# Queries and keys of both attentions of an audio tower: each clip's first token left out, 384 instead of 448 columns

## The chip, the cores and the metric

The kernel runs on one core of a Trainium2 chip. The metric is the device time of one launch in microseconds, the median of three runs. Engines are named as in the profile: PE (TensorE, matmuls), PEld (its weight loads), DVE (VectorE), ACT (ScalarE), POOL (GpSimd), SP (the DMA queue's issuer).

## The reference

64 audio clips of 7 tokens each, 448 tokens of 512 features, pass through an embedding, an attention, a ternary MLP, a second attention with a latent key and rotary parts, and a 4-bit MLP. What the change touches are the scores of the two attentions, over 16 heads of 128 features:

```python
# attention 0
k = jnp.einsum('ihd,bpd->biph', W_K, x)
q = jnp.einsum('ihd,bpd->biph', W_Q, x)
scores = jnp.einsum('biph,biqh->biqp', k, q)
mask = jnp.tril(jnp.ones((pos, pos), dtype=x.dtype))
masked = scores * mask - jnp.float32(10000000000.0) * (1.0 - mask)
attn = jax.nn.softmax(masked / jnp.sqrt(jnp.float32(d_head)), axis=-1)
...
# attention 1
kv = _rmsnorm(k_pass_lat, kv_a_ln_w) @ kv_b_proj_w.T
...
k = jnp.concatenate([k_pass, k_rot], axis=-1)
scores = jnp.einsum('bhqd,bhkd->bhqk', q, k) * scaling
scores = jnp.where(causal[None, None], scores, NEG)
probs = jax.nn.softmax(scores.astype(jnp.float32), axis=-1).astype(q.dtype)
```

A softmax over a clip's keys stays the same when one number is added to all logits of a query. So the score of a query with the clip's first key may be taken off all its scores, which is the same as using each key's difference to the first key; the first key then is zero. And the first query of a clip sees only itself, so its probability is 1 whatever its query is.

## The kernel before

The 448 tokens are four tiles of 112 (16 clips). Inside `xT` (the normalised tokens, features on the partitions, four blocks of 128 features) a tile takes 128 slots, in four groups of 28 tokens and 4 empty slots; `spread` picks the tokens out of the slots, `dense` reads the packed form. All matmuls of the attentions are in f32.

One head of attention 0 on PE, in this order (function `head` of the tensor block): `queries` (4 matmuls of 448 columns, from `xT` by the weights in `wring`, into PSUM bank `bq`), `keys` (4 of 448, into `bk`), `weigh_values` of the head before (4 of 112), `values` (16 of 128, into `bv`), the scores (4 of 112, into `bs`), `project` of the head before (4 of 448, into `acc`). In attention 1 the queries are the same, the keys are one matmul from `latT` by `wring`, the values are 4 from `latT`, and every second head begins with `rotary` (4 matmuls of 448 columns by `wrope`, for the head and the next) and has 16 records of `rotary_scores`.

ACT moves each result out of PSUM in the order `qrT` (rotary), `qT`, `kT`, `zT`, `vv`; it also runs the exponential between two parts of the softmax, and in attention 0 the absolute values and signs of the ternary weights, in attention 1 the decoded weights of the last MLP. DVE runs the softmax of a head as twelve small operations from `smM` (the scores times a mask) to `smT` (the probabilities, ready for PE), and between two heads the scale sums and rounding of the ternary weights (`group_sums`, `nearest`) or the 4-bit `decode`. POOL finishes the ternary weights and computes the roots of the norms (`root`).

The first head is written out by hand. For each tile, `by_tile` turns the normalised tile (4 transposes), waits for ACT's copy into `xT`, and runs the first head's keys, queries and values of that tile alone, 112 columns wide. Then 16 transposes of `hidden` load the residual into `acc`, and the loop over heads begins. The order of each queue is the order of the code; semaphores count the steps. A DMA queue (SP) loads `wring`, `woring` and the MLP's weights one head ahead.

Lines of the profile: L1307 `queries` and `keys` (one helper, `over_features`), L1325 `rotary`, L1362 the keys of attention 1, L1319 and L1374 the values, L1385 the scores, L1261 `weigh_values`, L1271 `project`, L1230 and L1279 transposes; ACT L618 `qT`, L620 `kT`, L625 `vv`, L727 `latT`, L580 `xT`, L569 the normalised tile; DVE L866 `smM`, L868 the sum over a clip's keys, L885 `smT`, L1078 a step of `decode`; POOL L438 `root`.

## Time and profile before

| | |
|---|---|
| median of 3 runs | 651.1 us (650.89 to 653.58) |
| the profiled execution | 652.36 us |
| its span, first to last instruction | 650.6 us |
| mean granted clock of PE | 0.992 |
| busy: PE, PEld, DVE, ACT, POOL | 97%, 69%, 72%, 43%, 32% |
| attention 0, heads 1 to 15 | about 58 to 274 us |
| attention 1, heads 0 to 15 | about 390 to 570 us |

A row of the timeline gives start, duration, engine, line, operation, the tile written and the tiles read, shapes and the count of merged records; in brackets the idle time of the engine ahead of it and what ended it. An f32 matmul leaves two records, each with its own weight load. A matmul's record is longer than the step from one to the next, as matmuls overlap.

### The profile page before, as it was taken

The numbers are of one execution on the slowest core, as the hardware profiler recorded it, in microseconds if no ns is written. First come the engines' busy times: TensorE is split into PE (matmuls) and PEld (weight loads), VectorE is DVE, ScalarE is ACT, GpSimd is POOL, SyncE is SP. The second block draws the span as 40 slices with busy tenths as digits, with TensorE's granted clock in tenths as the row PEclk, the third lists the DMA queues.
The fourth block names the chain that finished last, engine by engine and source line by source line (L and its number), as shares of the span: only waits on it lengthen the run. The fifth ranks groups of instructions, "written<-read, shape, count | busy, mean of one in ns | idle before, by whom it ended". The sixth has DMA issues, their size and how long they took to land. (4 is left out here: it accounts for less than half of the span.)

```text
span 650.6 us, 9722 instructions
## 1 busy us (share of the span) xinstructions
PE 630.6 (97%) x3134; PEld 446.9 (69%) x3134; DVE 468.7 (72%) x855; ACT 279.8 (43%) x463; POOL 207.7 (32%) x170
## 2 busy tenths in 40 slices
PE   7999999999999999999999999999999999999994
PEld 3458776666677766678888796665655656658883
DVE  4975977777777677567655646668668669888996
ACT  1345444455444444463443233333323333466783
POOL 2110454333444443327644330000000000016995
PEclk8999999999999999989999999999999999999998
DMA  8922755556665553000410003344334325000001
GB/s 255 335 100 87 291 191 199 197 191 237 218 252 189 188 210 139 18 0 1 126 38 0 1 1 95 108 109 130 106 90 141 111 76 158 21 1 1 1 3 56
DMA packets 26122, 76.00 MB, mean 117 GB/s; under 512 B 7041, under 2 KB 7041, under 8 KB 26097
## 3 DMA queue, kind: packets, MB, share of 16 engines
q1 hardware_dynamic: 26096, 75.69, 35.3%
q8 instruction: 13, 0.21, 0.1%
q14 instruction: 13, 0.10, 0.0%
HBM read 74.66 MB, written 1.02 MB: 116 GB/s over the span
## 5 line engine op out<-in xcount | busy, mean ns | idle before, releaser
L1307 PE MATMUL bank<-xT,wring 128*128 128x448 f32 (+1 forms) x456 | 152.8, 484 | 0.6 <-ACT xT L580 0.6
L1307 PEld LDWEIGHTS bank<-xT,wring 128*128 128x128 f32 x456 | 79.8, 190 | 67.0 <-issue 66.2
L438 POOL TENSOR_TENSOR rstd<-mv,half 112x1 f32<-112x1 f32 x32 | 17.6, 549 | 251.4 <-DVE mv L802 240.1
L1271 PE MATMUL acc<-zT,woring 128*128 128x448 f32 x240 | 95.6, 541 | 0.0
L454 POOL TENSOR_TENSOR regB<-regB 128x1536 bf16<-128x1536 bf16 (+1 forms) x18 | 49.8, 2768 | 133.1 <-DVE regB L915 133.1
L866 DVE TENSOR_TENSOR smM<-bank,causal 128x448 f32<-128x448 f32 x32 | 20.0, 625 | 74.6 <-PE bank L1385 74.4
L1271 PEld LDWEIGHTS acc<-zT,woring 128*128 128x128 f32 x240 | 43.3, 190 | 33.4 <-issue 33.4
L1319 PE MATMUL bank<-wring,xT 128*128 128x128 f32 x512 | 60.5, 275 | 0.0
L1319 PEld LDWEIGHTS bank<-wring,xT 128*128 128x128 f32 x512 | 58.7, 192 | 0.0
L455 POOL TENSOR_TENSOR regA<-regB 128x1536 bf16 (+2 forms) x18 | 50.7, 2819 | 2.8 <-POOL regB L454 2.2
L631 ACT ACTIVATE sm<-sm 128x28 f32<-128x28 f32 x32 | 7.2, 226 | 91.8 <-DVE sm L873 91.8
L1440 PE MATMUL bank<-xThi,tring 128*128 128x448 f32 x120 | 43.8, 365 | 0.0
L1440 PE MATMUL bank<-xTlo,tring 128*128 128x448 f32 x120 | 43.8, 365 | 0.0
L1261 PEld LDWEIGHTS bank<-smT,vv 128*128 128x128 f32 x256 | 32.2, 191 | 15.8 <-ACT qT L618 8.8
L625 ACT ACTIVATE vv<-bank 128x512 f32<-128x512 f32 x32 | 19.1, 597 | 51.4 <-PE bank L1319 45.6
L507 POOL TENSOR_TENSOR regB<-regB 128x448 f32<-128x448 f32 x33 | 37.0, 1155 | 0.0
L1261 PE MATMUL bank<-smT,vv 128*128 128x112 f32 x256 | 35.0, 280 | 0.9 <-issue 0.9
L1385 PE MATMUL bank<-kT,qT 128*128 128x112 f32 x256 | 34.2, 277 | 0.0
L1563 PE MATMUL bank<-xThi,gu_w 128*128 128x448 f32 x86 | 32.9, 382 | 1.0 <-ACT regB L755 0.8
L893 DVE TENSOR_REDUCE gsum<-dq 128x24 f32<-128x1536 bf16 x16 | 27.9, 1746 | 6.0 <-ACT dq L542 6.0
L618 ACT ACTIVATE qT<-bank 128x448 f32<-128x448 f32 x32 | 17.1, 534 | 35.2 <-PE bank L1307 35.2
L1385 PEld LDWEIGHTS bank<-kT,qT 128*128 128x128 f32 x256 | 31.1, 192 | 0.9
(187 smaller groups left out, 1222.5 us busy)
## 6 DMA issues: line engine op xcount, KB each, us to landing
wring<-wqkv SPq DMA_DIRECT2D x16, 768.0 KB, 5.2
regB<-wf SPq DMA_DIRECT2D x16, 768.0 KB, 6.7
wg<-wg SPq DMA_DIRECT2D x16, 768.0 KB, 8.0
regB<-words SPq DMA_DIRECT2D x128, 66.0 KB, 2.2
woring<-wo SPq DMA_DIRECT2D x32, 256.0 KB, 2.7
wring<-wq SPq DMA_DIRECT2D x16, 384.0 KB, 3.2
krT<-scales SPq DMA_DIRECT2D x16, 192.0 KB, 3.3
regB<-scales SPq DMA_DIRECT2D x16, 192.0 KB, 3.3
```

The lines of the kernel that those rows point to most:

```text
L454: link(nc.gpsimd.tensor_tensor(qr[:, cc], absw[s][:, cc], qd[:, cc], ALU.add))
L455: nc.gpsimd.tensor_tensor(wtern[:, bass.ds(j * 1536 + 512 * c, 512 * n)], qr[:, cc], sgnw[s][:, cc], ALU.mult).then_inc(tern_ready, n)
L507: nc.gpsimd.tensor_tensor(yT[:, o, :], yT[:, o, :], down[:, o, :], ALU.add).then_inc(y_added[o], 1)
L866: link(nc.vector.tensor_tensor(smM[:], score_bank[n][s][:, 0:NT].rearrange("p (t c) -> p t c", t=TILES), causal[:].unsqueeze(1).to_broadca ...
L893: nc.vector.tensor_reduce(gsum[:], absg[s].rearrange("p (c i) -> p c i", i=QG), AX.X, ALU.add).then_inc(gsum_ready, 1)
L1261: last = mm(b[:, tok(t)], vv[s][:, t, :], smT[:, t, :], start=True, stop=True)
L1271: last = mm(acc[o][:, 0:NT], woring[s][:, o * P:(o + 1) * P], zT[:], start=False, stop=at(j, HEADS - 2))
L1307: last = mm(dense(dst, tiles), w[:, at + k * P:at + (k + 1) * P], (spread, dense)[n](xT[:, k, :], tiles), start=(k == 0), stop=(k == KD - 1))
L1319: last = mm(bv[:, t * DH:(t + 1) * DH], xT[:, k, slots(t)], w[:, 1024 + k * P:1024 + (k + 1) * P], start=(k == 0), stop=(k == KD - 1))
L1385: last = mm(score_bank[n][s][:, tok(t)], qT[:, slots(t)], kT[:, tok(t)], start=(n == 0), stop=(n == 0 or t == TILES - 1))
L1440: last = mm(bank[2 * s + c][:, 0:NT], tring[s][:, 512 * c + k * P:512 * c + (k + 1) * P], xs[:, k, :], start=(k == 0 and i == 0), stop=(k ...
L1563: last = mm(bank[r % 4][:, 0:NT], gu_w[:, g, c * F1 + j * P:c * F1 + (j + 1) * P], xs[:, g, :], start=(i == 0), stop=(i == 1))
```

## The change

`x_step` holds, for each of the 384 tokens that are not the first of their clip, the difference of its `xT` column to the clip's first (`lat_step` the same for `latT`). Keys are computed from these, 384 columns at once and also in the first head, where they no longer go tile by tile; they are evicted into `kT` at the places of the later tokens, and the first token's place stays zero. Queries and rotary queries are computed for the later tokens only: PE streams `xT` through `later`, which leaves out one column of seven, writes 384 packed columns into PSUM, and ACT writes them into the later tokens' places of `qT` and `qrT`. POOL zeroes those three buffers once; so that they stay zero, the MLP's `silu` and `ssq` buffers move to others. DVE makes the two difference tensors, `x_step` in the room of `xTlo`.

```diff
+CPG = GT // SEQ
+LT = CPT * (SEQ - 1)
+NL = TILES * LT
...
+        x_step = nc.alloc_sbuf_tensor_at("x_step", [P, KD, NL], F32, offset=lo_at)
+        lat_step = x_step[:, 0, :]
...
-        silu = [qT[:, 0:NT], kT[:]]
+        silu = [x_[:].rearrange("p t c -> p (t c)") for x_ in (smM, smT)]
...
-        ssq = qrT[:, 0:NT]
+        ssq = krT[:, 0, :]
...
+        def clips(x):
+            return x.rearrange("p g (b j) -> p g b j", j=SEQ)
+        def later(x):
+            return clips(x)[:, :, :, 1:SEQ]
+        def packed(x, tiles=slice(0, TILES)):
+            return x[:, tiles.start * LT:tiles.stop * LT].rearrange("p (g b j) -> p g b j", b=CPG, j=SEQ - 1)
+        def steps_of(x):
+            return later(x), clips(x)[:, :, :, 0:1].to_broadcast([P, x.shape[1], CPG, SEQ - 1])
...
-                    sp.wait_ge(A[0]["v_done"], j - 1)
+                    sp.wait_ge(A[0]["s_done"], j - 1)
                 sp.dma_start(wring[s][:], wqkv0[j]).then_inc(A[0][f"w_in{s}"], 16)
...
-            for t in range(TILES):
+            root(0)
+            for x_ in qT, kT, qrT:
+                last = nc.gpsimd.memset(x_[:], 0.0)
+            last.then_inc(zeroed, 1)
+            for t in range(1, TILES):
                 root(t)
...
-                        nc.scalar.activation(spread(qrT), dense(bv), ACT.Copy).then_inc(rope_used, 1)
+                        nc.scalar.activation(later(spread(qrT)), packed(bv), ACT.Copy).then_inc(rope_used, 1)
+                    if n == 0 and first(j):
+                        act.wait_ge(zeroed, 1)
                     act.wait_ge(a["q_done"], j + 1)
-                    nc.scalar.activation(spread(qT), dense(bq), ACT.Copy).then_inc(a["q_used"], 1)
+                    nc.scalar.activation(later(spread(qT)), packed(bq), ACT.Copy).then_inc(a["q_used"], 1)
                     act.wait_ge(a["k_done"], j + 1)
-                    nc.scalar.activation(kT[:], key_bank[n][s][:, 0:NT], ACT.Copy).then_inc(a["k_used"], 1)
+                    nc.scalar.activation(later(dense(kT)), packed(key_bank[n][s]), ACT.Copy).then_inc(a["k_used"], 1)
...
+            dve.wait_ge(xT_ready, TILES)
+            nc.vector.tensor_tensor(x_step[:].rearrange("p k (g b j) -> p (k g) b j", b=CPG, j=SEQ - 1),
+                                    *steps_of(xT[:].rearrange("p k (g c) -> p (k g) c", c=GP)[:, :, 0:GT]),
+                                    ALU.subtract).then_inc(x_step_ready, 1)
             group_sums(0, 0)
             over_blocks(dve, HEADS, head0, steps)
...
+            dve.wait_ge(latT_ready, 1)
+            nc.vector.tensor_tensor(packed(lat_step), *steps_of(spread(latT)),
+                                    ALU.subtract).then_inc(lat_step_ready, 1)
             decode(0, 0, 0)
...
-            def over_features(n, dst, w, at, tiles):
+            def queries(n, w, tiles):
                 for k in range(KD):
-                    last = mm(dense(dst, tiles), w[:, at + k * P:at + (k + 1) * P], (spread, dense)[n](xT[:, k, :], tiles),
+                    last = mm(packed(bq, tiles), w[:, k * P:(k + 1) * P], later((spread, dense)[n](xT[:, k, :], tiles)),
                               start=(k == 0), stop=(k == KD - 1))
                 return last
...
-            def keys(w, tiles):
-                return over_features(0, bk, w, 512, tiles)
+            def keys(w):
+                for k in range(KD):
+                    last = mm(bk[:, 0:NL], w[:, 512 + k * P:512 + (k + 1) * P], x_step[:, k, :],
+                              start=(k == 0), stop=(k == KD - 1))
+                return last
...
-                    last = mm(dense(bv, tiles), wrope[:, k, :], dense(xT[:, k, :], tiles), start=(k == 0),
+                    last = mm(packed(bv, tiles), wrope[:, k, :], later(dense(xT[:, k, :], tiles)), start=(k == 0),
...
-                        mm(dense(key_bank[1][s]), w[:, 512:640], spread(latT), start=True,
+                        mm(key_bank[1][s][:, 0:NL], w[:, 512:640], lat_step, start=True,
...
-            by_tile(0, first_keys, first_queries_values)
+            by_tile(0, first_queries0, first_values)
```

`first_queries0` and `first_values` are the first head's queries and values of one tile. In the first head of attention 0, PE waits for `x_step_ready` ahead of `keys`; ahead of attention 1 it waits for `lat_step_ready` behind `latT_ready`.

What moves on PE is the first head of attention 0. Its rows before, from the second tile's transposes to the first scores (`acc<-ident,xhat` are transposes of a tile, `bank<-xT,wring` keys or queries, `bank<-wring,xT` values, `bank<-kT,qT` the scores):

```order
L1230 MATMUL acc<-ident,xhat 128x112 x4
L1307 MATMUL bank<-xT,wring 128x112 x4
L1230 MATMUL acc<-ident,xhat 128x112 x4
L1307 MATMUL bank<-xT,wring 128x112 x4
L1319 MATMUL bank<-wring,xT 128x128 x4
L1307 MATMUL bank<-xT,wring 128x112 x4
...
L1307 MATMUL bank<-xT,wring 128x112 x8
L1319 MATMUL bank<-wring,xT 128x128 x4
L1279 MATMUL acc<-ident,hidden 128x112 x16
L1385 MATMUL bank<-kT,qT 128x112 x4
```

PE at the same place in the changed kernel:

```order
L1266 MATMUL acc<-ident,xhat 128x112 x4
L1342 MATMUL bank<-xT,wring 128x96 x4
L1266 MATMUL acc<-ident,xhat 128x112 x4
L1354 MATMUL bank<-wring,xT 128x128 x4
L1342 MATMUL bank<-xT,wring 128x96 x4
...
L1342 MATMUL bank<-xT,wring 128x96 x4
L1354 MATMUL bank<-wring,xT 128x128 x4
L1315 MATMUL acc<-ident,hidden 128x112 x16
L1348 MATMUL bank<-x_step,wring 128x384 x4
L1422 MATMUL bank<-kT,qT 128x112 x4
```

Per tile one group of four matmuls is gone, and four wide ones stand between the transposes of `hidden` and the scores.

On DVE, between the last embedded tile and the first head's softmax, before:

```order
L848 TENSOR_SCALAR nmean<-mv 112x1
L893 TENSOR_REDUCE gsum<-dq 128x24 [waits absg_ready]
L899 TENSOR_SCALAR gscale<-gsum 128x24 [waits gsum_ready]
L893 TENSOR_REDUCE gsum<-dq 128x24 [waits absg_ready,gscale_ready]
L899 TENSOR_SCALAR gscale<-gsum 128x24 [waits gsum_ready]
```

DVE at the same place in the changed kernel, with one operation named `x_step`:

```order
L877 TENSOR_SCALAR nmean<-mv 112x1
L954 TENSOR_TENSOR x_step<-xT 128x1536 [waits xT_ready]
L922 TENSOR_REDUCE gsum<-dq 128x24 [waits absg_ready]
L928 TENSOR_SCALAR gscale<-gsum 128x24 [waits gsum_ready]
L922 TENSOR_REDUCE gsum<-dq 128x24 [waits absg_ready,gscale_ready]
```

The sums of the weights' scales now stand behind one operation more, which waits for the last tile of `xT`.

## Rows read from the trace of the kernel before

**Rows 1.** The page, busy us (share of the span), count of records by engine.

```profile
PE 630.6 (97%) x3134; PEld 446.9 (69%) x3134; DVE 468.7 (72%) x855; ACT 279.8 (43%) x463; POOL 207.7 (32%) x170
```

**Rows 2.** Groups by shape, PE, 57 to 277 us: busy us, mean ns | idle.

```profile
L1307 PE MATMUL bank<-xT,wring 128*128 128x448 f32 x240 | 92.7, 539 | 0.0
```

**Rows 3.** The same view, 389 to 572 us (attention 1).

```profile
L1307 PE MATMUL bank<-xT,wring 128*128 128x448 f32 x120 | 47.6, 539 | 0.0
L1325 PE MATMUL bank<-xT,wrope 128*128 128x448 f32 x56 | 22.2, 539 | 0.0
```

**Rows 4.** Timeline of a head of attention 0.

```profile
101.11 6.18 PE L1307 MATMUL bank<-xT,wring 128*128 128x448 f32 x16
...
107.13 1.04 PE L1261 MATMUL bank<-smT,vv 128*128 128x112 f32 x8
...
112.67 0.62 DVE L866 TENSOR_TENSOR smM<-bank,causal 128x448 f32<-128x448 f32 x1 [2.57 <-PE bank L1385]
```

**Rows 5.** Groups by shape, PE, whole span.

```profile
L1307 PE MATMUL bank<-xT,wring 128*128 128x112 f32 x96 | 12.6, 276 | 0.6 <-ACT xT L580 0.6
```

**Rows 6.** Timeline, start of attention 1.

```profile
387.39 0.63 ACT L727 ACTIVATE latT<-bank,cols_s 128x448 f32<-128x448 f32 x1 [0.18 <-PE bank L1540]
...
389.62 0.93 PE L1362 MATMUL bank<-latT,wring 128*128 128x448 f32 x2
...
393.43 3.19 PE L1307 MATMUL bank<-xT,wring 128*128 128x448 f32 x8
...
398.25 1.12 PE L1261 MATMUL bank<-smT,vv 128*128 128x112 f32 x8 [0.88 <-issue]
```

**Rows 7.** Timeline of an odd head of attention 1.

```profile
444.36 0.91 PE L1362 MATMUL bank<-latT,wring 128*128 128x448 f32 x2
...
444.56 0.54 ACT L618 ACTIVATE qT<-bank 128x448 f32<-128x448 f32 x1 [2.42 <-PE bank L1307]
445.16 0.97 PEld L1261 LDWEIGHTS bank<-smT,vv 128*128 128x128 f32 x8 [0.60 <-ACT qT L618]
```

**Rows 8.** Groups by shape, ACT, whole span.

```profile
L625 ACT ACTIVATE vv<-bank 128x512 f32<-128x512 f32 x32 | 19.1, 597 | 51.4 <-PE bank L1319 45.6 <-PE bank L1374 5.8
...
L620 ACT ACTIVATE kT<-bank 128x448 f32<-128x448 f32 x32 | 17.4, 543 | 31.8 <-PE bank L1307 27.0 <-PE bank L1362 4.8
```

**Rows 9.** Timeline, start of attention 0.

```profile
49.14 0.81 ACT L569 ACTIVATE xhat<-hidden,nmr,rstd 112x512 f32<-112x512 f32 x1
...
50.66 0.55 PE L1230 MATMUL acc<-ident,xhat 112*128 112x112 f32 x4
...
51.25 0.54 ACT L580 ACTIVATE xT<-acc 128x448 f32<-128x448 f32 x1 [1.29 <-PE acc L1230]
...
55.53 1.70 PE L1279 MATMUL acc<-ident,hidden 112*128 112x112 f32 x16
...
57.06 1.06 PE L1385 MATMUL bank<-kT,qT 128*128 128x112 f32 x8
...
62.05 0.62 DVE L885 TENSOR_TENSOR smT<-smQ,clip 128x448 f32<-128x448 f32 x1
...
63.99 1.04 PE L1261 MATMUL bank<-smT,vv 128*128 128x112 f32 x8
```

**Rows 10.** Timeline, the scores of head 15 of attention 1.

```profile
565.54 0.62 DVE L866 TENSOR_TENSOR smM<-bank,causal 128x448 f32<-128x448 f32 x1 [0.19 <-PE bank L1385]
```

**Rows 11.** Timeline, POOL at the second root of the startup.

```profile
9.49 0.55 POOL L438 TENSOR_TENSOR rstd<-mv,half 112x1 f32<-112x1 f32 x1 [2.66 <-DVE mv L802]
```

**Rows 12.** Groups by shape, DVE, whole span.

```profile
L868 DVE TENSOR_REDUCE sm<-smM 128x28 f32<-128x448 f32 x32 | 30.8, 961 | 1.1
```

**Rows 13.** Stretches: length, busy us (records) of PE, PEld, DVE, ACT, POOL, PEclk, DMA.

```profile
8.00:12.00 4.00, 2.13 (x11) 1.31 (x12) 3.27 (x9) 1.45 (x4) 0.55 (x1) 0.97 1.01 371
12.00:16.00 4.00, 4.00 (x7) 1.43 (x6) 0.00 (x0) 0.00 (x0) 0.00 (x0) 0.61 1.03 254
...
575.00:577.00 2.00, 1.30 (x7) 0.43 (x5) 1.86 (x7) 1.48 (x3) 0.92 (x2) 1.00 0.00 0
```

More of the change, by code:

```diff
@@ L166, in audio_tower @@
         xThi = sb("xThi", [P, KD, NT], F32R)
+        lo_at = (nc.sbuf_base + 31) // 32 * 32
         xTlo = sb("xTlo", [P, KD, NT], F32R)
+        x_step = nc.alloc_sbuf_tensor_at("x_step", [P, KD, NL], F32, offset=lo_at)
+        lat_step = x_step[:, 0, :]
         wring = [sb(f"wring{s}", [P, 1536], F32) for s in range(2)]
@@ L222, in audio_tower @@
         zeros_ready, const_ready = sem("zeros_ready"), sem("const_ready")
+        zeroed, x_step_ready, lat_step_ready = sem("zeroed"), sem("x_step_ready"), sem("lat_step_ready")
         var_ready, rstd_ready, xhat_ready = sem("var_ready"), sem("rstd_ready"), sem("xhat_ready")
@@ L421, in _ @@
                                          channel_multiplier=-1))
-            for x_ in qT, qrT, latT:
-                nc.gpsimd.memset(x_[:].rearrange("p (g c) -> p g c", c=GP)[:, :, GT:GP], 0.0)
+            nc.gpsimd.memset(latT[:].rearrange("p (g c) -> p g c", c=GP)[:, :, GT:GP], 0.0)
             for k in range(KD):
@@ L1302, in project_last @@
                    stop=True).then_inc(acc_done, 1)
-            def over_features(n, dst, w, at, tiles):
+            def queries(n, w, tiles):
                 for k in range(KD):
-                    last = mm(dense(dst, tiles), w[:, at + k * P:at + (k + 1) * P], (spread, dense)[n](xT[:, k, :], tiles),
+                    last = mm(packed(bq, tiles), w[:, k * P:(k + 1) * P], later((spread, dense)[n](xT[:, k, :], tiles)),
                               start=(k == 0), stop=(k == KD - 1))
                 return last
-            def queries(n, w, tiles):
-                return over_features(n, bq, w, 0, tiles)
-            def keys(w, tiles):
-                return over_features(0, bk, w, 512, tiles)
+            def keys(w):
[3 more added lines that the diff above has]
+                return last
             def values(w, t):
@@ L1352, in phase @@
                         pe.wait_ge(a["k_used"], j)
-                    if n == 0 and not first(j):
-                        keys(w, ALL_TILES).then_inc(a["k_done"], 1)
+                    if n == 0:
+                        if first(j):
+                            pe.wait_ge(x_step_ready, 1)
+                        keys(w).then_inc(a["k_done"], 1)
                     if n == 1:
@@ L1400, in attention, with first_queries0, first_values @@
                         heads_back(n, t + 2)
-            def first_keys(t):
+            def first_queries0(t):
                 if t == 0:
                     pe.wait_ge(A[0]["w_in0"], 16)
-                last = keys(wring[0], only(t))
+                last = queries(0, wring[0], only(t))
                 if t == TILES - 1:
-                    last.then_inc(A[0]["k_done"], 1)
-            def first_queries_values(t):
-                for done, ins in (("q_done", queries(0, wring[0], only(t))), ("v_done", values(wring[0], t))):
-                    if t == TILES - 1:
-                        ins.then_inc(A[0][done], 1)
-            by_tile(0, first_keys, first_queries_values)
+                    last.then_inc(A[0]["q_done"], 1)
+            def first_values(t):
+                last = values(wring[0], t)
+                if t == TILES - 1:
+                    last.then_inc(A[0]["v_done"], 1)
+            by_tile(0, first_queries0, first_values)
             hidden_over(0)
@@ L1545, in _ @@
             pe.wait_ge(latT_ready, 1)
+            pe.wait_ge(lat_step_ready, 1)
             attention(1)
```

## The prediction, made before the changed kernel ran

> **What bounds the kernel now.** The page's list of busy times comes first: PE is busy for 97% of the span and no other engine comes near it [rows 1]. That alone proves little, since the share is an average, so the two attentions are read one by one. The groups by shape show that in attention 0 the 448-column matmuls on `wring` make 240 records [rows 2], and in attention 1 there are 120 more, with 56 on `wrope` [rows 3]. One f32 matmul leaves two records, so these are 120, 60 and 28 instructions; with the one key matmul of each head of attention 1, 224 in all. A mean of 539 ns is one record's latency; what counts is the pace. In a head of attention 0, 16 such records run from 101.11 to 107.13 us, which is 6.02 / 16 = 0.376 us a record [rows 4], or 0.84 ns a column. The 112-column matmuls of the first heads take 12.6 / 96 = 0.131 us a record [rows 5], more than their columns would need (112 x 0.84 = 94 ns): the weight load sets that pace, so short matmuls gain nothing from fewer columns. In both attentions the waiting stands on the other engines: DVE waits 2.57 us for a head's scores [rows 4]. So in the middle of both attentions PE's instruction stream is the bound, and a column removed there is time removed, unless a wait takes its place.
>
> **The change, part by part.** A 448-column instruction becomes one of 384: its records step by 384 x 0.84 = 0.322 us, and the instruction takes 2 x 64 x 0.84 ns = 0.107 us less.
>
> *Attention 0, heads 1 to 15.* 15 x 8 = 120 instructions x 0.107 = **12.8 us**. Behind them stands ACT's eviction of the queries, which four key matmuls still cover, and DVE's softmax, whose slack of 2.57 us a head shrinks by 0.86 and stays positive. All of it counts.
>
> *Attention 1, queries.* Heads 2 to 15: 14 x 4 x 0.107 = **6.0 us**. Head 1 is different: there PE already stood still, waiting for the probabilities of head 0, which came at 398.25, 4.82 us after the scores ended at 393.43 [rows 6]. That chain is DVE's and ACT's and keeps its length. Four queries and one key of 384 columns need 10 records x 0.322 = 3.2 us of those 4.82, so the gain of head 1 becomes idle time: 0.
>
> *Rotary queries.* 7 x 4 x 0.107 = **3.0 us**; the ones of the first pair are 112 columns wide and gain nothing.
>
> *Attention 1, keys.* The one key matmul of a head covers the eviction of the queries. It starts at 444.36, the eviction runs from 444.56 for 0.54 us, and PE's next weight load waits for its end, until 445.16 [rows 7]. From start to that load are 0.80 us, of which PE works 0.75. With 384 columns PE works 0.64, but the load still waits for the eviction. How much shorter is that? 448 elements take 543 ns and 512 take 597 [rows 8], 0.84 ns an element, so 64 fewer save 0.054 us. Head 0 gains the full 0.107, heads 2 to 15 gain 0.054 each: **0.9 us** instead of 1.6.
>
> *The start of attention 0.* Before, the first head's keys, queries and values are spread over the four tiles. Now a tile has queries and values only; the keys stand behind the 16 transposes of `hidden`, as 8 records. Two costs come. First, seven groups of 8 records, 0.89 us each (the transposes and five groups take from 50.66 to 55.53), stood ahead of the last tile's transposes at 50.66; now there are five, so PE would be there at 48.9, but must wait for the last normalised tile, which ACT finishes at 49.14 + 0.81 = 49.95 [rows 9]. Second, nothing stands between the keys and the scores, so the eviction of the keys is bare. From 50.0: transposes 0.42, values, queries and values 0.89 each, `hidden` 57.06 - 55.53 = 1.53, which is 54.6; keys 8 x 0.322 = 2.57, to 57.2; eviction, with the latencies seen around 444.56, 0.2 + 0.49 + 0.06 [rows 7], to 57.97. Before, the scores started at 57.06 [rows 9]. Loss: **0.9 us**. `x_step` itself is hidden: the last eviction of `xT` ended at 51.79 before, and 1536 elements at the 0.62 us per 448 of a broadcast product [rows 9] are 2.1 us, done by 53.9, ahead of 54.6; if it took twice as long, 1.4 us would show. DVE's group sums are queued behind it, and they only feed a DMA that the ternary code needs after the first softmax. The next wait, the first probabilities, had 63.99 - 62.67 = 1.32 us of slack [rows 9]; head 1's 8 shorter instructions use up 0.86 of it, and 0.4 is left.
>
> *Start of attention 1.* `lat_step` follows `latT`, evicted at 387.39 + 0.63 = 388.02; at most 0.62 us on DVE brings it to 388.7, and PE reaches the first key at 389.62 [rows 6]. It costs 0. If it were not covered it could cost its own 0.6. Decode is queued behind it and has until the first scores at 393.43.
>
> *The end of attention 1.* In head 15, DVE decodes before the softmax and waited only 0.19 us for the scores [rows 10]. PE now comes 0.48 us earlier than that (4 x 0.107 and 0.054), DVE does not; 0.48 - 0.19 = **0.3 us** of head 15's gain is given back, as the exponentials gate what follows. In the other odd heads the same lateness has some 9 us to vanish in.
>
> *Startup.* POOL zeroes `qT`, `kT` and `qrT` whole, between its first and second root. It sat idle there for 2.66 us [rows 11], which holds three fills. SP's wait for `s_done` in place of `v_done` stands behind one for `o_done`, which comes later still. Both cost 0; the `silu` and `ssq` buffers cost 0 too.
>
> Sum: 12.8 + 6.0 + 3.0 + 0.9 - 0.9 - 0.3 = **21.5 us**. The profiled execution took 652.36 us, so it would take 630.9. That execution is 1.26 us over the median of 651.1; on the median the forecast is **629.6 us**.
>
> **A price that the trace leaves open.** Queries and rotary now stream `xT` in runs of six columns with one left out, 64 gaps an instruction. The nearest row from below: attention 0 streams in runs of 28 with four left out and attention 1 streams densely, and both read 539 ns [rows 2, 3]: a gap costs nothing. From above: DVE's sum over a clip, where every element lies seven from the last, takes 961 ns for 448 elements where the product over as many takes 0.62 us [rows 4, 12], about half an element for each jump. If a gap cost g columns, 148 instructions x 64 x g x 1.68 ns = 15.9 g us would be lost. I take g = 0, since the TensorE rows are the nearer ones: the same engine, the same operand.
>
> The Trainium skill ("Advanced Engine Details and Errata", SBUF Cachelines) speaks against this edit: it says that reads want at least two hits on one 16-byte line. By that rule some of these runs would touch a line for a single f32; at one lost column for each of two such lines in four runs, the sum would be 21.5 - 8.0 = 13.5 us and the time 637.6. Rows 2 and 3 don't contradict it, as their runs fill whole lines.
>
> **The rivals.**
> 1. *The new idle time lowers the clock.* From 8 to 12 us PE stood still for 1.87 of 4 us, and its granted clock, 0.97 there, was 0.61 from 12 to 16, a mixture of 2.4 and 1.2 GHz; from 575 to 577, with 0.70 of 2 us idle, it stayed full [rows 13]. The new gaps are 1.05 us near 49 and 1.6 us before 398, the second nearly as long as the idle time ahead of that drop. A drop like it loses 4 x (0.03 + 0.39) = 1.7 us. One gives 631.3, two give 633.0. Chance 0.18.
> 2. *Evictions with gaps are slow.* ACT now writes runs of six. If that doubled its 0.54 us, attention 1's wait for the queries [rows 7] would grow by 0.49 us in 15 heads: 7.4 us, and 637. Against it: `qT`, written in runs of 28, takes 0.54 as `kT` does, which is written whole [rows 7, 8]. Chance 0.05.
> 3. *Gaps cost a part of a column*, g = 0.5, the price of DVE's row: 8.0 us less gained, 637.6. For it speaks only that row, another engine's. Chance 0.06. The rule of the skill quoted above comes to the same time.
> 4. *The other side: each run of six is streamed as eight columns*, g = 2. Then 31.8 us are lost against 21.5 gained: **661.4 us**, slower. It decides at g = 1.35 (21.5 / 15.9), and no row shows TensorE paying anything for a gap. Chance 0.04.
> 5. *The change doesn't do what it says*: something other than columns sets the pace of the wide matmuls, and the time stays. The step from 0.131 to 0.376 us between 112 and 448 columns speaks against it [rows 4, 5]. Chance 0.02.
>
> **How the numbers follow.** The forecast has the remaining 0.65. Faster by over 0.5% (3.3 us, about what a measurement of this kernel can tell from no change) are the forecast and rivals 1 to 3: 0.94; within it rival 5: 0.02; slower rival 4: 0.04. Low end: all 224 instructions gain 0.107 us and the start costs nothing, 24.0 us, so 627.1. High end: two drops of the clock and gaps at g = 0.2 (3 us), so 636.0. Rivals 2 to 5, 0.17, lie outside.
>
> **What would show it.** Right: 384-column records every 0.322 us in both attentions; heads of attention 0 shorter by 0.86 us; in attention 1 PE's load of the probabilities still waiting for `qT`; in head 1 a longer wait for the probabilities; DVE no longer waiting for head 15's scores; the first scores 0.9 us later. Wrong: a pace that stays near 0.376, ACT evictions over 0.6 us, a slice with half clock near 50 or 398, or PE waiting for `x_step`.

## The result, and the profile after

The changed kernel takes 632.2 us (median of four runs, 631.2 to 635.6), beside 651.0 us for the kernel before in the same session: a ratio of 0.971, 95% interval 0.969 to 0.974. That is 18.8 us less. The forecast was 21.5 us less and 629.6 us; its range, 627.1 to 636.0, holds the result. The profiled execution took 632.36 us with a span of 630.6. PE is still the busy engine; compare [rows 1]:

```profile
PE 605.8 (96%) x3110; PEld 443.0 (70%) x3110; DVE 472.8 (75%) x857; ACT 276.0 (44%) x463; POOL 209.2 (33%) x171
```

The pace is what the prediction took it to be. In the groups by shape (line, names, shapes, count, then busy us and mean ns of one record) the queries' records and the keys' are equally long:

```profile
L1342 PE MATMUL bank<-xT,wring 128*128 128x384 f32 x240 | 82.3, 485 | 0.0
...
L1348 PE MATMUL bank<-x_step,wring 128*128 128x384 f32 x128 | 43.9, 486 | 0.0
```

The queries (L1342) read `xT` in runs of six with gaps, the keys (L1348) read `x_step` without a gap: 485 and 486 ns, where 448 columns took 539 [rows 2]. Eight records of either kind follow each other in 2.58 us, 0.322 us each (in one head the queries start at 102.53, the keys at 105.11 and the weighing at 107.69). So a gap costs TensorE nothing here. The first head's queries, 96 columns instead of 112, kept their 0.131 us a record (32 records, 4.2 us): short matmuls gained nothing, as foreseen. ACT now writes both `qT` and `kT` in runs of six with gaps, and its evictions became shorter instead of longer:

```profile
L649 ACT ACTIVATE kT<-bank 128x384 f32<-128x384 f32 x32 | 15.7, 491 | 21.4 <-PE bank L1348 17.5 <-PE bank L1399 3.8
L647 ACT ACTIVATE qT<-bank 128x384 f32<-128x384 f32 x32 | 15.4, 482 | 28.8 <-PE bank L1342 28.8
```

From 543 ns for 448 columns, 64 fewer at the 0.84 ns an element of [rows 8] make 489 as an estimate without any cost of gaps; 491 and 482 were measured.

Where the span's 20.0 us come from is read off a few marks of the timeline: the first transposes of attention 0 on PE, and the first record of the scores of each head. From one mark to the next:

| stretch | before, us | after, us | gain | forecast |
|---|---|---|---|---|
| start to first transposes of attention 0 | 42.26 | 43.55 | -1.29 | 0 |
| to the first scores (head 0) | 14.80 | 15.84 | -1.04 | -0.9 |
| head 0's scores to head 2's | 25.77 | 25.72 | 0.05 | 1.71 |
| head 2's scores to head 15's, 13 heads | 186.94 | 175.84 | 11.10 | 11.1 |
| to attention 1's first scores | 122.68 | 120.88 | 1.80 | 0.1 |
| attention 1, head 0's scores to head 15's | 171.94 | 162.25 | 9.69 | 9.8 |
| to the end | 86.21 | 86.56 | -0.35 | -0.3 |

Thirteen heads of attention 0 take 13.53 us each instead of 14.38, which is within a hundredth of 8 x 0.107 less, and a pair of heads of attention 1 takes 22.08 instead of 23.47. Two rows missed, the first and the third. Within the third, head 1's step shrank as foreseen, from 11.39 to 10.59 us, but head 2's grew from 14.38 to 15.13. The 1.80 us of the fifth is not the change's: in the profile before, the first 224-column matmuls of the MLP ran at a granted clock of 0.60 (285 to 289 us), in the one after at 1.00. Over the 13 profiled executions of this study that stretch took 120.88 to 121.28 us where the clock stayed at 1.00 there, and 122.35 to 122.79 where it fell. The changed kernel itself lies at both ends, 120.88 here and 122.54 in its later profile.

What PE waited for, in us in total, times, and the longest:

```profile
PE bank L1236 <- DVE regA L834: 2.4, 1, 2.4
...
PE bank L1297 <- issue: 1.4, 1, 1.4
...
PE bank L1297 <- ACT qT L647: 1.3, 1, 1.3
...
PE acc L1266 <- ACT xhat L596: 0.9, 1, 0.9
...
PE bank L1422 <- ACT kT L649: 0.7, 1, 0.7
```

The wait for `xhat`, the last normalised tile, the forecast counted, and the one for `kT` is the bare eviction of the keys. The one marked issue is head 1 of attention 1, where PE waits for the first probabilities: 0.88 us before [rows 6], longer now, as foreseen, and from head 0's scores to head 1's it takes 7.66 us in both kernels. The one for `qT` is new. The one for `regA` is the startup, 1.1 us before. In the timeline of the startup (start, duration, engine, line, operation, tiles, shapes) the fills of POOL lie beside three tiny operations of DVE:

```profile
6.48 1.79 DVE L840 TENSOR_SCALAR unseen<-seen 128x7 f32<-128x7 f32 x1
...
6.56 1.72 DVE L841 TENSOR_SCALAR unseen<-seen 128x7 f32<-128x7 f32 x1
6.63 1.65 DVE L843 TENSOR_SCALAR shift<-shift 128x1 int32<-128x1 int32 x1
6.85 0.52 POOL L467 MEMSET qT<- 128x512 f32 x1
...
7.31 0.47 POOL L467 MEMSET kT<- 128x448 f32 x1
...
7.73 0.52 POOL L467 MEMSET qrT<- 128x512 f32 x1
8.33 0.81 DVE L834 TENSOR_SCALAR regA<-regA,mv,rstd 112x1024 f32<-112x1024 f32 x1
...
9.29 0.96 PE L1236 MATMUL bank<-ident,regA 112*128 112x112 f32 x8 [2.41 <-DVE regA L834]
...
12.08 4.43 PE L1249 MATMUL acc<-regA 128*112 128x512 f32 x6 [1.83 <-ACT regA L582]
```

Seven columns on DVE take 1.79 us, where the same operation took 0.17 before, and all three end near 8.28, as POOL's last fill does (7.73 + 0.52 = 8.25). Behind them in DVE's queue stands the first tile's normalisation (L834), at 8.33 us instead of 6.94; PE's first transposes wait for it, and the first embedding matmul starts at 12.08 instead of 10.72. The prediction looked for idle time on POOL [rows 11] and not at what POOL's work does to its neighbour. The Trainium skill ("SBUF — State Buffer", SBUF: two separate sides) says that DVE, in some of its operations, and GpSimd use a shared pair of SBUF ports, which the one that starts first holds for its whole instruction while the other fully blocks. That all three operations end within 0.03 us of the last fill agrees with it; but by their rows the first of them began 0.37 us ahead of the first fill, so the rows don't show which of the two took the ports first.

The new wait, for `qT`, is in head 2 of attention 0:

```profile
72.16 3.09 POOL L482 TENSOR_TENSOR regA<-regB 128x1536 bf16<-128x1536 bf16 x1
...
73.74 1.55 DVE L899 TENSOR_TENSOR sm<-sm,unseen 128x28 f32<-128x28 f32 x1
...
75.76 0.23 ACT L660 ACTIVATE sm<-sm 128x28 f32<-128x28 f32 x1 [4.99 <-DVE sm L902]
75.90 1.47 ACT L560 ACTIVATE regB<-regB 128x1536 bf16<-128x1536 f32 x1
...
76.46 2.74 PE L1348 MATMUL bank<-x_step,wring 128*128 128x384 f32 x8
...
77.27 1.47 ACT L561 ACTIVATE regB<-regB 128x1536 bf16<-128x1536 f32 x1
...
78.64 1.47 ACT L569 ACTIVATE dq<-wg 128x1536 bf16<-128x1536 f32 x1
...
80.02 0.47 ACT L647 ACTIVATE qT<-bank 128x384 f32<-128x384 f32 x1
...
80.54 1.15 PE L1297 MATMUL bank<-smT,vv 128*128 128x112 f32 x8 [1.33 <-ACT qT L647]
```

POOL's second ternary product runs from 72.16 to 75.25, and DVE's subtraction on 28 columns, 0.19 us in a quiet head, takes 1.55 us and ends with it. So the exponential (L660) comes late, and ACT, which goes in order, then has signs, absolute values and the group's absolute values of the ternary weights to do, three times 1.47 us, before it evicts the queries at 80.02. PE has done its keys by 79.2 and waits 1.33 us. The same block stood in the profile before, where PE's own work only just covered it:

```profile
77.63 0.52 ACT L618 ACTIVATE qT<-bank 128x448 f32<-128x448 f32 x1
...
78.20 1.02 PEld L1261 LDWEIGHTS bank<-smT,vv 128*128 128x128 f32 x8 [0.40 <-ACT qT L618]
78.37 1.04 PE L1261 MATMUL bank<-smT,vv 128*128 128x112 f32 x8
```

There the eviction ended at 78.15, PE's weight load already waited for it, and the matmul came at 78.37. The slack was 0.2 us at most, and the forecast took 1.7 us out of PE's work on these two heads. From head 0's first scores to the end of this eviction it took 21.09 us before (57.06 to 78.15) and 21.10 after (59.39 to 80.49): from head 0's scores to head 2's the time is that of this chain.

At the start of attention 0 the order is as foreseen, with the keys' eviction between keys and scores:

```profile
54.42 1.70 PE L1315 MATMUL acc<-ident,hidden 112*128 112x112 f32 x16
...
55.96 2.76 PE L1348 MATMUL bank<-x_step,wring 128*128 128x384 f32 x8
...
58.75 0.49 ACT L649 ACTIVATE kT<-bank 128x384 f32<-128x384 f32 x1 [1.78 <-PE bank L1348]
...
59.39 1.11 PE L1422 MATMUL bank<-kT,qT 128*128 128x112 f32 x8 [0.67 <-ACT kT L649]
```

At the end, the scores of head 15 find DVE late, and the wait of [rows 10] is gone, as foreseen. DVE now starts 1.47 us after the scores' first record (544.08) where it started 1.15 after it, so 0.32 us of the gain is given back:

```profile
545.55 0.62 DVE L895 TENSOR_TENSOR smM<-bank,causal 128x448 f32<-128x448 f32 x1
```

In attention 1 PE's load of the probabilities still waits for the queries' eviction, as foreseen. The two records of the key matmul make 0.64 us, and the load comes 0.74 us after their start, against 0.80 before [rows 7]:

```profile
442.73 0.81 PE L1399 MATMUL bank<-x_step,wring 128*128 128x384 f32 x2
442.93 0.49 ACT L647 ACTIVATE qT<-bank 128x384 f32<-128x384 f32 x1 [2.09 <-PE bank L1342]
...
443.47 0.97 PEld L1297 LDWEIGHTS bank<-smT,vv 128*128 128x128 f32 x8 [0.55 <-ACT qT L647]
```

### The profile page after: what moved, and what is told of

The parts are those of the page before. It is cut to its first block and busy times, and to the rows that moved or that the text cites. A ratio compares the mean times of both kernels' runs of the same rounds, so it can differ in the third digit from the quotient of the medians.

```text
span 630.6 us, 9680 instructions
## 1 busy us (share of the span) xinstructions
PE 605.8 (96%) x3110; PEld 443.0 (70%) x3110; DVE 472.8 (75%) x857; ACT 276.0 (44%) x463; POOL 209.2 (33%) x171
## 5 line engine op out<-in xcount | busy, mean ns | idle before, releaser
L1342 PE MATMUL bank<-xT,wring 128*128 128x384 f32 (+1 forms) x304 | 90.8, 441 | 0.6 <-ACT xT L607 0.6
L1342 PEld LDWEIGHTS bank<-xT,wring 128*128 128x128 f32 x304 | 53.0, 190 | 34.5 <-issue 7.8
L660 ACT ACTIVATE sm<-sm 128x28 f32<-128x28 f32 x32 | 7.2, 226 | 95.5 <-DVE sm L902 95.5
L1348 PE MATMUL bank<-x_step,wring 128*128 128x384 f32 x128 | 43.9, 486 | 0.0
L1348 PEld LDWEIGHTS bank<-x_step,wring 128*128 128x128 f32 x128 | 24.2, 190 | 16.7
```

The costliest lines, as they stand in the source:

```text
L1342: last = mm(packed(bq, tiles), w[:, k * P:(k + 1) * P], later((spread, dense)[n](xT[:, k, :], tiles)), start=(k == 0), stop=(k == KD - 1))
L1348: last = mm(bk[:, 0:NL], w[:, 512 + k * P:512 + (k + 1) * P], x_step[:, k, :], start=(k == 0), stop=(k == KD - 1))
```

## The experiments

The marks of the table above, for the kernels that follow (us; "head" is a steady head of attention 0, "pair" two heads of attention 1):

| kernel | first transposes | to first scores | scores 0 to 2 | head | pair |
|---|---|---|---|---|---|
| before | 42.26 | 14.80 | 25.77 | 14.38 | 23.47 |
| changed | 43.55 | 15.84 | 25.72 | 13.53 | 22.08 |
| fills moved | 42.40 | 15.84 | 25.74 | 13.53 | 22.08 |
| absolute values earlier | 42.56 | 15.84 | 25.29 | 13.53 | 22.08 |
| keys only | 42.87 | 15.84 | 25.78 | 13.95 | 23.47 |
| queries only | 43.12 | 16.33 | 25.73 | 13.95 | 22.08 |
| absolute values and loads earlier | 43.01 | 15.84 | 24.35 | 13.53 | 22.08 |
| first keys earlier | 43.13 | 15.00 | 25.66 | 13.53 | 22.08 |
| values first | 44.62 | 15.84 | 25.73 | 13.53 | 21.86 |
| all four | 41.10 | 14.99 | 24.29 | 13.53 | 21.86 |

**The fills moved.** The three fills go behind POOL's last root of the startup.

```diff
-            root(0)
-            for x_ in qT, kT, qrT:
-                last = nc.gpsimd.memset(x_[:], 0.0)
-            last.then_inc(zeroed, 1)
-            for t in range(1, TILES):
+            for t in range(TILES):
                 root(t)
             for t in range(TILES):
                 root(t)
                 root(t)
+            for x_ in qT, kT, qrT:
+                last = nc.gpsimd.memset(x_[:], 0.0)
+            last.then_inc(zeroed, 1)
```

> The changed kernel with POOL's three fills of qT, kT and qrT moved behind its last root of the start (49.45 us in the changed kernel), where DVE has no work until x_step. Theory (the fills hold DVE's three small operations after the first statistics, and with them the first tile's normalisation): those three fall from 1.65 to 1.79 us each to about 0.15 to 0.17 as before the change, the normalisation starts near 6.94 instead of 8.33 us, the embedding's first matmul near 10.7 instead of 12.08, the first transposes of attention 0 near 42.3 instead of 43.55: 1.3 us less on the whole, all of it ahead of attention 0. Rival (the start is set by the loads, or by the new order of POOL's queue): the first tile starts earlier but the transposes of attention 0 stay at 43.5, 0 us. Attention 0's head 2 keeps its wait for qT of 1.3 us under both.

Measured: 631.9 us (630.8 to 633.1), ratio to before 0.969 [0.967, 0.971]. The timeline of DVE:

```profile
6.28 0.17 DVE L839 TENSOR_SCALAR unseen<-seen 128x7 f32<-128x7 f32 x1
...
6.36 0.16 DVE L840 TENSOR_SCALAR unseen<-seen 128x7 f32<-128x7 f32 x1
6.43 0.14 DVE L842 TENSOR_SCALAR shift<-shift 128x1 int32<-128x1 int32 x1
6.81 0.81 DVE L833 TENSOR_SCALAR regA<-regA,mv,rstd 112x1024 f32<-112x1024 f32 x1 [0.24 <-POOL rstd L460]
```

The three operations are back at 0.14 to 0.17 us, the normalisation starts at 6.81, the embedding at 10.86 and attention 0's transposes at 42.40. So the fills do hold DVE. How much of that reaches the end is less plain than the expectation had it. In the kernels with the fills in their first place the embedding starts at 11.6 to 12.1 us, as DVE gets in behind the second fill (1.33 us) or the third (1.79); but attention 0 then starts anywhere from 42.56 to 44.62, in the order of the granted clock from 12 to 16 us, where the first embedding runs: at 42.56 and 42.87 with 1.00, at 43.01 to 43.55 with 0.57 to 0.66, at 44.59 and 44.62 with 0.50. In the changed kernel's profile, behind 4 us in which PE was busy for 0.96, it was a mixture of 1.2 and 2.4 GHz (columns: stretch, its length, busy us and records of PE, PEld, DVE, ACT and POOL, granted clock, DMA share, GB/s):

```profile
12.00:16.00 4.00, 3.92 (x6) 1.64 (x7) 0.69 (x1) 0.00 (x0) 0.00 (x0) 0.58 1.05 254
```

and in the profile of the next kernel, which has the same startup, it was full, 2.4 GHz, behind 4 us with PE busy for 1.04:

```profile
12.00:16.00 4.00, 4.00 (x15) 1.95 (x16) 0.53 (x1) 0.01 (x1) 0.00 (x0) 1.00 1.04 231
```

What decides between the two these rows do not tell. Where the first embedding lasts the same 5.3 us, the transposes follow its start by 31.5 us: 10.72 to 42.26 before, 12.08 to 43.55 after, 10.86 to 42.40 here. There the fills cost about 1.2 us. The other profiles with the fills moved, of the kernels with all four edits below, start attention 0 at 41.10 and 41.40 with a clock of 1.00, 1.2 to 1.8 us ahead of the two above with 1.00; at 0.57 to 0.66 the difference is 0.6 to 1.3. The last experiment asks what is left of that on a median.

**Absolute values earlier.** ACT takes the group's absolute values (1.47 us) ahead of a head's exponential.

```diff
+                    if n == 0 and not at(j, HEADS - 2) and not at(j, HEADS - 1):
+                        group_abs(j + 2, s, u + 1)
                     act.wait_ge(a["logit_ready"], j + 1)
...
-                    if n == 0 and not at(j, HEADS - 2) and not at(j, HEADS - 1):
-                        group_abs(j + 2, s, u + 1)
```

> The changed kernel with ACT's absolute values of a group (1.47 us, dq from wg) moved from behind the exponential of a head to ahead of it, in attention 0. Theory (in head 2 PE waits 1.33 us for qT because from head 0's scores to that eviction runs a chain of fixed length over DVE, POOL and ACT, 21.1 us before the change and 21.1 after it, while PE now needs it after 19.8 instead of 21.3 us; 1.47 us of ACT's work is taken out of that chain): the wait falls to 0.2 us or less, the step from head 1's scores to head 2's from 15.13 to about 13.6 us, all other steps of attention 0 stay at 13.53, the whole 1.3 to 1.6 us less. Rival (the wait has another cause, POOL's or DVE's, or the group's load comes so late that the exponential waits for it, as it lands 9.9 us after its issue at 64.20): the step stays at 15 us or more, 0 us or slower.

Measured: 631.1 us (629.2 to 632.4), ratio 0.968 [0.965, 0.970]. From head 0's scores to head 2's it takes 25.29 us: 0.43 less, not 1.3 or more. Both readings were half right, as the timeline shows:

```profile
74.35 1.48 ACT L569 ACTIVATE dq<-wg 128x1536 bf16<-128x1536 f32 x1 [4.55 <-DMA wg<-wg]
...
75.74 0.21 ACT L662 ACTIVATE sm<-sm 128x28 f32<-128x28 f32 x1
...
79.12 1.15 PE L1297 MATMUL bank<-smT,vv 128*128 128x112 f32 x8 [0.90 <-ACT qT L647]
```

ACT waited 4.55 us for the load of `wg`, until 74.35, so the exponential came at 75.74, though its logits were there at 74.75. PE's wait is shorter, 0.90, but there.

**Keys only, queries only.** Each half of the change alone, two kernels; the evictions and their places in `qT`, `qrT` and `kT` go with them. Keys only:

```diff
-                last = mm(packed(bq, tiles), w[:, k * P:(k + 1) * P], later((spread, dense)[n](xT[:, k, :], tiles)),
+                last = mm(dense(bq, tiles), w[:, k * P:(k + 1) * P], (spread, dense)[n](xT[:, k, :], tiles),
...
-                last = mm(packed(bv, tiles), wrope[:, k, :], later(dense(xT[:, k, :], tiles)), start=(k == 0),
+                last = mm(dense(bv, tiles), wrope[:, k, :], dense(xT[:, k, :], tiles), start=(k == 0),
```

> Only the keys' part of the change: queries and rotary queries of all 448 tokens, read and evicted whole, as before; keys from x_step and lat_step, 384 columns; the fills and first-head order as in the changed kernel. Theory (time goes by streamed columns, 0.107 us for 64 of them): a head of attention 0 takes 13.95 us (14.38 less 4 x 0.107), a pair of heads of attention 1 takes 23.36 (23.47 less 2 x 0.054, as PE waits there for the eviction of qT; 23.26 if the whole 0.107 counts), head 2's wait for qT is about 0.6 us, half-way between none and 1.33. Rival (the strided reading of the queries holds back part of their gain): keys alone take more than half of the 0.855 us that a head of attention 0 gained, so a head takes less than 13.9.

Queries only:

```diff
-                last = mm(bk[:, 0:NL], w[:, 512 + k * P:512 + (k + 1) * P], x_step[:, k, :],
+                last = mm(dense(bk), w[:, 512 + k * P:512 + (k + 1) * P], spread(xT[:, k, :]),
...
-                        mm(key_bank[1][s][:, 0:NL], w[:, 512:640], lat_step, start=True,
+                        mm(dense(key_bank[1][s]), w[:, 512:640], spread(latT), start=True,
```

> Only the queries' part of the change: queries and rotary queries for the later tokens; keys of all 448 tokens from xT and latT, evicted whole, as before (x_step and lat_step are still made, but not read; the first head's keys stay behind the residual's transposes). Theory: a head of attention 0 takes 13.95 us (14.38 less 4 x 0.107), a pair of heads of attention 1 takes 22.19 (23.47 less 12 x 0.107), so the two parts add up to the changed kernel's 13.53 and 22.08. Rival (reading with gaps, runs of six columns of seven, costs TensorE something): a head takes more than 14.0 us and a pair more than 22.3.

Measured: 647.4 us (647.0 to 649.5), ratio 0.994 [0.992, 0.996], and 639.1 us (638.3 to 640.2), ratio 0.981 [0.979, 0.983]. A head of attention 0 takes 13.95 us in both, as expected: each half gives 4 x 0.107 there, and dense keys and gapped queries give the same. In attention 1 both expectations missed. Keys alone give a pair 0.00 us, 23.47; queries alone give it all, 22.08 where 22.19 was expected. So the shorter key matmul is worth nothing there. The last 0.11 us of a pair, 2 x 0.054, comes from the shorter eviction of the queries, for which PE waits whatever the keys do. And in both kernels the stretch from head 0's scores to head 2's stays at 25.7 to 25.8 us, as it does in the kernel before and the changed one. Four kernels with 0 to 1.7 us less for PE to do in it have one length: PE doesn't set it.

**Absolute values and loads earlier.** As two kernels above, and `wg` is loaded about one head earlier, so that ACT finds it.

```diff
-                if not at(j, HEADS - 1):
-                    group_load(j + 1, 1 - s)
+                    group_load(1, 1)
                 if not first(j, 2):
+                    if not at(j, HEADS - 2) and not at(j, HEADS - 1):
+                        group_load(j + 2, s)
                     group_scales(j, s)
...
+                    group_load(2, 0)
                     group_scales(0, 0)
+                    group_load(3, 1)
                     group_scales(1, 1)
```

> As the run with the absolute values ahead of the exponential, and the loads of wg issued about one head earlier (group 3 ahead of the second scale load, from head 2 on two heads ahead instead of one). In that run ACT waited until 74.35 us for the load of wg, the exponential of head 1 came 1.0 us late, and from head 0's scores to head 2's it took 25.29 us, where all other kernels so far took 25.7 to 25.8. Theory (a chain over DVE, POOL and ACT of fixed length sets this stretch, and the late load gave back 1.0 of the 1.47 us taken out of it): without that wait the stretch takes 24.2 to 24.4 us (PE's own work: 10.59 + 13.53 = 24.12), PE's wait for qT in head 2 is 0.2 us or less, the later steps stay at 13.53. Rival (the earlier loads collide with others, or POOL's block of DVE sets the end): the stretch stays at 25.2 us or more.

Measured: 24.35 us for the stretch, and

```profile
70.14 1.48 ACT L572 ACTIVATE dq<-wg 128x1536 bf16<-128x1536 f32 x1
...
75.23 0.23 ACT L665 ACTIVATE sm<-sm 128x28 f32<-128x28 f32 x1 [3.62 <-DVE sm L905]
...
78.11 0.47 ACT L650 ACTIVATE qT<-bank 128x384 f32<-128x384 f32 x1
...
78.63 0.97 PEld L1300 LDWEIGHTS bank<-smT,vv 128*128 128x128 f32 x8 [0.58 <-ACT qT L650]
```

The absolute values run at 70.14 in time that ACT had free, and the eviction of the queries ends at 78.58. PE's load for the weighing still waits for it, until 78.63, but the keys, begun at 75.93, keep PE until 78.51 at 0.322 us a record, so PE loses about 0.1 us there. By the same count the changed kernel loses 1.5 (from 76.46 + 2.58 to 80.54). The stretch of 24.35 us is near PE's own 10.59 + 13.53 = 24.12. ACT's part in the chain is shown; the links ahead of it, over DVE and POOL, are read from the rows and no run moved them. The whole took 632.3 us (632.2 to 632.6), ratio 0.971 [0.968, 0.973]: by the median nothing of the gain is left. In this profile the stretch up to attention 1's first scores took 1.9 us more than in the changed kernel's (122.77 and 120.88), the stretch whose half clock comes and goes. What the edit is worth on a median is left to the last experiment.

**First keys earlier.** The first head's keys go ahead of the residual's transposes.

```diff
+            pe.wait_ge(x_step_ready, 1)
+            keys(wring[0]).then_inc(A[0]["k_done"], 1)
             hidden_over(0)
             attention(0)
```

The loop's first phase no longer issues them.

> The changed kernel with the first head's eight key records of attention 0 ahead of the 16 transposes of the residual instead of behind them. Theory (the start of attention 0 lost time because the eviction of the keys is bare between keys and scores): the transposes, 1.5 us, now cover that eviction, PE's wait of 0.7 us for kT goes, and the first scores come about 15.1 us after the first transposes of attention 0 instead of 15.84. If x_step is late (it ended at 54.26, PE gets there at 54.42), a wait for it of a few tenths of a us shows in its place. Rival (the loss is in the waits for the last normalised tile alone): the first scores stay at 15.8 us.

Measured: 15.00 us to the first scores instead of 15.84, and 632.8 us for the whole (631.5 to 633.7), ratio 0.972 [0.969, 0.974].

```profile
54.01 2.75 PE L1348 MATMUL bank<-x_step,wring 128*128 128x384 f32 x8
...
56.59 1.70 PE L1315 MATMUL acc<-ident,hidden 112*128 112x112 f32 x16
...
56.79 0.49 ACT L649 ACTIVATE kT<-bank 128x384 f32<-128x384 f32 x1 [0.24 <-PE bank L1348]
...
58.13 1.06 PE L1420 MATMUL bank<-kT,qT 128*128 128x112 f32 x8
```

The keys' eviction (56.79) lies beside the transposes (56.59 to 58.1), and PE shows no wait for it nor for `x_step`. The eviction was the larger part of the loss at the start of attention 0.

**Values first.** In the even heads of attention 1, after the first, the values stand between the keys and the weighing.

```diff
+                    early = n == 1 and s == 0 and not first(j)
+                    if early:
+                        pe.wait_ge(rope_used, u + 1)
+                        for t in range(TILES):
+                            last = mm(bv[:, t * DH:(t + 1) * DH], latT[:, slots(t)], w[:, 640:768],
+                                      start=True, stop=True)
+                        last.then_inc(a["v_done"], 1)
                     pe.wait_ge(a["q_used"], j + 1)
```

> The changed kernel with the values of the even heads of attention 1 ahead of the weighing of the head before, so that eight value records stand between the key matmul and the point at which PE needs the queries evicted. The two split runs say that the shorter key matmul gains nothing in attention 1 and that the shorter eviction of qT does. Theory (after the key matmul PE stands still for the eviction, 431.03 to 431.77 us for two records of 0.322, so about 0.1 us a head): a pair of heads takes 21.98 us or slightly less instead of 22.08, 0.7 us less on the whole. Rival (the step from the keys to the weighing is PE's own, a change of weights or of shape): the pair stays at 22.08 us, or grows, as the eviction of z comes later.

Measured: a pair takes 21.86 us, 0.22 less; the whole 632.3 us (630.6 to 633.9), ratio 0.970 [0.967, 0.973].

```profile
445.27 0.81 PE L1399 MATMUL bank<-x_step,wring 128*128 128x384 f32 x2
...
445.92 1.05 PE L1405 MATMUL bank<-wring,latT 128*128 128x128 f32 x8
...
446.81 1.04 PE L1297 MATMUL bank<-smT,vv 128*128 128x112 f32 x8
```

From the keys to the next records it is 0.65 us now instead of 0.74, PE's own 2 x 0.322: the standing time of about 0.1 us was the wait for the queries. The eight value records then take 0.89 us to the next step where they took 1.00 behind the weighing. Why they do was not tried.

**All four.** The edits of the four kernels named fills, absolute values and loads, first keys, values.

> All four edits on the changed kernel: fills behind the last root, absolute values ahead of the exponential with earlier loads of wg, the first keys ahead of the residual's transposes, values ahead of the weighing in the even heads of attention 1. Theory: the gains add up, 0.9 to 1.3 us ahead of attention 0, 0.7 at its first scores, 1.4 up to head 2's scores, 0.7 in attention 1: 3.7 to 4.1 us less than the changed kernel, about 628.3 us against 632.2. Rival (they shift each other's waits, as the first softmax and the first group sums of attention 0 start earlier against the same loads): 2 us or less.

Measured: 628.2 us (626.2 to 628.6), ratio 0.964 [0.962, 0.967]. The gains of the stretches stand side by side, as the last line of the table shows. But the single edits had hardly moved a median, so the sum was measured once more on one chip, beside the changed kernel and beside three edits without the fills.

> The changed kernel itself, as the yardstick of the two kernels run beside it. The single edits moved their own stretches by 0.8 to 1.5 us, but their medians (631.1 to 632.8) hardly differ from the 632.24 of the changed kernel, as the clock at the start differs between executions by about as much. Theory (the stretches count, the rest is the clock): about 632 us, between 631 and 633.

> The changed kernel with three of the four edits: absolute values ahead of the exponential with earlier loads of wg, first keys ahead of the residual's transposes, values ahead of the weighing in even heads of attention 1; the fills stay where the change put them. Theory (stretches add up): 0.84 + 1.37 + 1.54 = 3.75 us less than the changed kernel beside it. Rival (single edits that left the medians alone leave them alone together, and the 4 us of all four came from the fills or from luck with the clock): under 1.5 us less.

> All four edits again, beside the changed kernel on one chip. Theory: 0.9 to 1.3 us less than the kernel with three edits (the fills no longer hold DVE's first operations), 4.6 to 5.1 us less than the changed kernel. Rival (the start is set by the loads whenever the first embedding runs at full clock): 0.3 us or less between three edits and four.

| kernel | median, us | range | ratio to before |
|---|---|---|---|
| changed | 632.6 | 631.3 to 635.3 | 0.970 [0.968, 0.972] |
| three edits | 628.6 | 628.1 to 631.5 | 0.965 [0.963, 0.968] |
| all four | 628.1 | 627.3 to 628.7 | 0.964 [0.961, 0.966] |

Three edits take 4.1 us less than the changed kernel, near the 3.75 of their stretches; the rival falls. The fills add 0.4 us by the medians, with ranges that overlap. That is neither the 0.9 to 1.3 expected nor clearly nothing: what the fills cost a median stays open, from nothing to about 1 us. The version with all four edits beats both kernels.

## Why the prediction was right, and where it was wrong

*The pace by columns* was right, 0.322 us a record at 384 columns in both attentions, and with it rivals 2 to 5 fell: gaps cost neither TensorE (485 beside 486 ns) nor ACT (491 and 482 ns beside the estimate of 489) anything. The rule of the Trainium skill that the prediction quoted ("Advanced Engine Details and Errata", SBUF Cachelines), as priced there, would have cost 8 us; the runs show nothing of it for this f32 operand.

*Attention 0, heads 1 to 15*, 12.8 us: heads 3 to 15 gave their share within a hundredth. Head 1 gave its share too, and head 2 lost it again, so the two together gave 0.05 us and 1.7 us are missing. The step that failed is "ACT's eviction of the queries, which four key matmuls still cover". That holds in a steady head; in head 2 a chain from the first softmax over DVE's rounding, POOL's ternary products, the late exponential and ACT's weights sets the eviction, and had 0.2 us of slack at most. The run with absolute values and loads earlier shows ACT's part by taking 1.4 us out of that chain.

*Attention 1*: queries and rotary 9.0 and head 1's gain turned into idle time were right. The 0.9 us under "keys" has the right size and the right wait, that for the queries' eviction, but is booked under the wrong name. The eviction that became shorter is that of the queries, so the saving belongs to the queries' half; the keys' half alone is worth nothing in a steady pair of attention 1, as the two split kernels show. The sum didn't suffer, but who had kept only the keys would have been wrong.

*The start of attention 0* lost 1.04 us, against 0.9: the mechanism was right, the bare eviction being worth 0.84. *The end* lost 0.32 in head 15 against 0.3, and `x_step` (1.76 us) stayed hidden. *The startup* failed, at "It sat idle there for 2.66 us [rows 11], which holds three fills". POOL had the time, but DVE, beside it, did not. Where the first embedding lasted equally long, this cost 1.2 to 1.3 us.

*The clock*: in the profiled execution the new gaps lowered nothing; the granted clock was 1.00 from 48 to 52 and from 385 to 389 us, and 1.00 around both gaps in the changed kernel's later profile too, so rival 1 didn't happen in either. The clock did matter where the change has no part, at the first embedding and at the start of the first MLP, by up to 2 us either way, which is as much as most of the steps above.

With the two failed steps and the start put right, the sum is 21.5 - 1.3 - 1.7 - 0.1 = 18.4 us; the medians gave 18.8 in the first session and 19.8 in the last (652.4 - 632.6). That the result lies inside the range is in part luck: the room up to 636.0 was made for drops of the clock and for gaps, which cost nothing, and what used it were two steps to which the prediction gave no price.

## What to carry to other kernels

Take the slack of a wait from the tightest head, not from a steady one: the first heads after a pipeline fills can stand on another chain, and when the busiest engine gets faster such a chain takes over at once. An operation that fits into its own engine's idle time may still block the neighbour's queue; look at who works beside it. And when one of two shortened instructions hides behind an eviction, ask which of the two that eviction belongs to.

## What the runs showed of the hardware that was not expected

A fill on GpSimd of 448 to 512 f32 columns, 0.47 to 0.56 us, held VectorE operations of one and seven columns over two or three fills in a row: 1.2 to 1.8 us instead of 0.14 to 0.17. VectorE got in between the second and the third fill in some executions (1.33 us) and behind all three in others (1.79). Moving the fills took this away. Beside a GpSimd product of two SBUF operands (72.16 to 75.25 us) a VectorE subtraction of 28 columns took 1.55 us instead of 0.19 and ended with it, while the multiplication from PSUM and the sum ahead of it (0.62 and 0.97 us) ran beside it at their usual length; no run moved the product, so this cause is read from the rows alone.
